# One bias matmul of 384 columns per image in place of two of 192 in a vision tower's patch embedding

**Profile.** The page is one execution under the profiler, slowest core; times in us unless marked ns, Lnnn a source line. Parts: engine busy times, 40 slices in busy tenths (PEclk is TensorE's granted clock), DMA queues, the critical chain, the costliest instruction groups (busy, mean ns, idle before and its releaser), DMA issues.

```text
span 4657.3 us, 126372 instructions
## 1 busy us (share of the span) xinstructions
PE 4409.7 (95%) x40576; PEld 3577.2 (77%) x40576; DVE 3072.0 (66%) x7502; ACT 2391.4 (51%) x4414; POOL 1881.4 (40%) x3092
## 2 busy tenths in 40 slices
PE   4899999999999999999999999999999999999996
PEld 3677777877877877877777877877787877877874
DVE  3566666767666667667667766666667667666753
ACT  1454555555554555555555555555555555555552
POOL 3343433434433433434433433433444434433431
PEclk7899999999999999999999999999999999999997
DMA  3455555555555555555555555555555555555542
GB/s 65 84 94 98 97 98 97 102 98 99 102 96 94 101 100 98 102 98 99 95 99 97 102 100 95 100 99 93 100 101 95 102 101 96 101 100 97 101 81 43
DMA packets 512581, 444.65 MB, mean 95 GB/s; under 512 B 117695, under 2 KB 487495, under 8 KB 512528
## 3 DMA queue, kind: packets, MB, share of 16 engines
q1 hardware_dynamic: 468816, 337.76, 42.0%
q0 software_dynamic: 32768, 101.88, 11.3%
q10 hardware_dynamic: 10944, 4.33, 0.7%
HBM read 143.28 MB, written 21.80 MB: 35 GB/s over the span
## 4 chain that ended last, share of the span: by engine, by line
PE 78%; DVE 8%; issue 5%; ACT 3%; POOL 2%; SPq 1%; DMA 1%; ACTq 0%; POOLq 0%; DVEq 0%
PE ps L568 11%; PE ps L769 11%; PE ps L721 9%; PE ps L748 9%; PE ps L638 6%; PE ps L618 4%; PE ps L627 4%; PE ps L702 3%; ACT P L1022 2%; PE ps L673 2%; PE ps L682 2%; PE ps L683 2%; PE ps L603 2%; DVE mx L1214 2%; PE ps L594 2%
## 5 line engine op out<-in xcount | busy, mean ns | idle before, releaser
L1214 DVE TENSOR_REDUCE mx<-ps 98x4 f32<-98x788 f32 (+2 forms) x1536 | 1294.9, 868 | 507.4 <-PE ps L721 504.1
L1022 ACT ACTIVATE P<-ps 99x788 f32<-99x788 f32 (+2 forms) x1536 | 1087.9, 743 | 412.3 <-PE ps L748 388.5
L721 PE MATMUL ps<-Ks,Qs 96*98 96x197 bf16 (+2 forms) x6144 | 720.9, 244 | 48.9 <-ACT P L1022 24.7
L418 POOL CAST parts<-rest 128x396 bf16<-128x396 f32 x384 | 198.4, 517 | 1385.5 <-DVE rest L1207 1385.4
L748 PEld LDWEIGHTS ps<-Qs,Ks 99*99 99x99 bf16 (+1 forms) x6144 | 542.3, 126 | 209.1 <-issue 102.7
L748 PE MATMUL ps<-Qs,Ks 99*99 99x197 bf16 (+2 forms) x6144 | 673.2, 243 | 11.6 <-DVE mx L1214 2.5
L769 PE MATMUL ps<-P,V 128*32 128x197 f32 x12288 | 611.5, 317 | 15.0 <-POOL P L455 14.3
L721 PEld LDWEIGHTS ps<-Ks,Qs 96*99 96x99 bf16 (+1 forms) x6144 | 555.8, 128 | 90.6 <-ACT P L1022 34.1
L568 PE MATMUL ps<-w_s,xb 128*98 128x192 f32 x3072 | 591.1, 343 | 0.0
L568 PEld LDWEIGHTS ps<-w_s,xb 128*98 128x98 f32 x3072 | 548.1, 258 | 1.1
L987 ACT ACTIVATE parts<-ps 128x396 bf16<-128x396 f32 x384 | 192.6, 502 | 529.6 <-PE ps L683 354.1
(11 more groups left out here) (107 smaller groups left out, 6629.4 us busy)
## 6 DMA issues: line engine op xcount, KB each, us to landing
Qs<-parts SPq DMA_DIRECT2D x768, 99.0 KB, 3.5
Ks<-parts SPq DMA_DIRECT2D x768, 99.0 KB, 3.7
xb<-in_x POOLq DMA_DIRECT2D x384, 196.0 KB, 4.2
Qs<-parts SPq DMA_DIRECT2D x768, 49.5 KB, 3.5
Ks<-parts SPq DMA_DIRECT2D x768, 49.5 KB, 3.3
packed<-O SPq DMA_DIRECT2D x512, 74.2 KB, 2.6
spread<-inv_dram SPq DMA_DIRECT2D x512, 74.2 KB, 2.4
xb<-in_x POOLq DMA_DIRECT2D x128, 189.0 KB, 4.6
```

The lines of the kernel that those rows point to most:

```text
L721: mm = pe.matmul(dst, Qs[s][0:SR, hd, tile_cols(2 * b + a)], Ks[s][0:SR, hd, image_cols(b, 0, keys)], start=(s == 1), stop=True, skip_grou ...
L1022: nc.scalar.activation(dst, score_slot(z, ROWS[a], lo, TOK - lo), ACT.Exp, scale=SCALE).then_inc(exp_done[s].sem, 1)
L1214: dve.tensor_reduce(mx[0:ROWS[a], b, a, GH * g:GH * (g + 1)].rearrange("p (k h) -> p k h", k=2), score_slot(z, ROWS[a], 0, keys), AX_X, AL ...
```

**Starting point.**

| | before |
|---|---|
| time, median of 3 runs | 4671.45 us (4667.93 to 4684.93) |
| profiled execution, time | 4658.95 us |
| profiled execution, span | 4657.3 us |
| TensorE matmul, busy | 4409.7 us (95%), 40576 instructions |
| TensorE weight load, busy | 3577.2 us (77%), 40576 instructions |
| VectorE, busy | 3072.0 us (66%) |
| ScalarE, busy | 2391.4 us (51%) |
| GpSimd, busy | 1881.4 us (40%) |
| patch matmuls (L568), busy | 591.1 us, 3072 instructions, mean 343 ns |
| their weight loads (L568), busy | 548.1 us, mean 258 ns |

**Computes.**

```python
def _L0_tok_ref(x, W1, b1, ln_w, ln_b, W2, b2):
    ...
    patches = _patchify(x)
    h = jnp.einsum('bnd,de->bne', patches, W1) + b1
    mu = jnp.mean(h, axis=-1, keepdims=True)
    var = jnp.mean(jnp.square(h - mu), axis=-1, keepdims=True)
    h = (h - mu) * jax.lax.rsqrt(var + EPS) * ln_w + ln_b
    h = jax.nn.gelu(h, approximate=False)
    return jnp.einsum('bnd,de->bne', h, W2) + b2
...
h = _L0_tok_ref(x, L0_tok_W1, ...)
h = jnp.concatenate([cls_tok per image, h], axis=1)
h = h + _L0_attn_ref(_layernorm(h), ...)
h = h + _L0_ffn_ref(_layernorm(h), ...)
```

**Change tried.** For the first tile of an image one bias matmul of 384 columns writes the bias over both tiles: its moving operand is `b1_s`, read twice through a broadcast of stride 0. The second tile's call has no bias matmul, and its float32 matmuls add to what the first tile's call has written.

```diff
                 dst = ps[0:HALF, 6 + b, a * D:(a + 1) * D]
-                pe.matmul(dst, ones_b[:, :], b1_s[:, :], start=True, stop=False)
+                if a == 0:
+                    both = ps[0:HALF, 6 + b, 0:2 * D].rearrange("p (a d) -> p a d", a=2)
+                    pe.matmul(both, ones_b[:, :], b1_s[:, :].unsqueeze(1).to_broadcast([65, 2, D]),
+                              start=True, stop=False, skip_group_check=True)
                 for q in range(STEPS):
                     mm = pe.matmul(dst, xb[:, b, 7 * a:7 * a + 7, q:q + PATCH * (GRID - 1) + 1:PATCH],
-                                   w1_s[:, q, :], start=False, stop=(q == STEPS - 1))
+                                   w1_s[:, q, :], start=False, stop=(q == STEPS - 1), skip_group_check=True)
                 if a == 1:
                     mm.then_inc(patch_mm.sem, 1)
```

**After the run.** Run time stayed within half a per cent, down by 0.29%.

| | before | after |
|---|---|---|
| median of 22 runs each | 4674.15 us (4659.27 to 4707.16) | 4666.75 us (4645.74 to 4682.15) |
| ratio, 95% interval | | 0.9971 (0.9957 to 0.9985) |
| profiled execution, span | 4657.3 us | 4654.1 us |
| TensorE matmul, busy | 4409.7 us, 40576 instructions | 4397.2 us, 40448 instructions |
| TensorE weight load, busy | 3577.2 us | 3566.1 us |

The ratio is worth 13.6 us (0.0029 x 4674), with its interval 7 to 20 us; the two medians lie 7.4 us apart, the means of the same runs 12.5 us. So the times are compared over many runs, and the traces are read for single steps.

A forecast was written before the change was run, and what follows sets the result against it. TensorE was taken to set the time; at most 17 us could go, but two excesses of 0.08 us a pair gave 5 us over 64 pairs. Forecast 4667 us, about 4 us gained; 8 in 10 between 4651 and 4683 us.

The forecast's parts named there:

- removed work on TensorE, so many us: TensorE's bias steps: of four bias matmuls a pair two go, at most 0.27 us a pair, 17 us over 64 pairs.
- What stays is the same number of columns, at 0.08 us per 192: Bias matmuls: 2 x 384 columns replace 4 x 192; bare streaming of 192 takes 0.08 us, two steps of 384 0.32 to 0.34.
- Two excesses of 0.04 us a pair: Bias steps on TensorE: next matmul starts 0.12 us after the bias, 0.04 above bare streaming; two a pair, 5 us over 64.
- The feared side: Second tiles' first patch matmul loses cover for its weight load: 0.12 us exposed at both, 15 us lost, time 4687 us.
- The work moved delays nothing that is not given back: Bias work moved from second tile to first: 0.08 us within the same pair; first tile already held the wait for the bank.

**Why the prediction held for the time and missed the cause.**

The prediction was 4667 us, a gain of 4 us, nine chances in ten that the time stays within 0.5%. The median came out at 4666.75 us, and the ratio of 0.9971 (0.9957 to 0.9985) lies within 0.5%. That the median met the forecast to a microsecond is luck: by the ratio the gain is 13.6 us, three times what was forecast, and it came another way.

- **The main cause is one that the prediction did not have.** VectorE's add of epsilon to the variance was held up by a causal select of GpSimd that started 4 to 26 ns ahead of it: about 545 ns in place of 170, in 51 of 55 turns before and in 13 after. GpSimd's power waited for the add, and TensorE's product with V for the select behind that; that step fell from 422 to 237 ns. With the bias left as it was and only the select put off by one small memset, the kernel took 0.9973 and, in a second run, 0.9968 (0.9953 to 0.9983) of the time before: the whole gain by the ratio (at equal granted clock an estimated 8 and 13 us). With the bias merged and the add delayed so that it was blocked in 52 of 55 turns, it took 0.9997 (0.9980 to 1.0013) on the same chip, where the unchanged kernel run as a control gave 1.0010. The sum "removed work on TensorE, so many us" had no term for a race of two other engines.
- **One result seems to stand against it.** On a second chip the kernel with the merged bias and the blocked add came out at 0.9958 (0.9940 to 0.9975), and one with the merged bias and no blocked add at 0.9958 too. But the runs of the first had a higher granted clock of TensorE (0.9816 on the mean against 0.9803), and the time falls by some 5 us for each 0.001 of it; at equal clock the kernel without the collision is 8 us (4 to 12) faster, an estimate from a straight line through these runs. What stays open is the merged bias's own part, with the add blocked: 4 us (1 to 7) on the first chip and 12 us (8 to 16) on the second, at equal clock.
- **"What stays is the same number of columns, at 0.08 us per 192" was wrong.** The columns moved to the first tiles cost 4 ns at one image and nothing at the other: with a bias of 192 columns there, and none in the second tiles, the four distances around the bias were 412, 460, 546 and 325 ns, with 384 columns 416, 460, 546 and 325. Ahead of a float32 matmul a short bias matmul does not cost its own columns: the pixel matmul behind it took 241 to 248 ns in place of some 170, and behind the longer bias 165 to 168. That the weight load of the pixels, which streams nearly all the time there, fills this time is the likely reason and was only argued. The Trainium skill, TensorE: Matmul & The Clock Gate, section Step-by-step: what each phase is for, says that the next tile's weights load while this tile's matmul runs; the trace agrees as far as the overlap goes: in one tile of the unchanged kernel the first weight load of the pixels ran from 2007.47 to 2007.72 us, and the record of the bias matmul from 2007.43 to 2007.71.
- **"Two excesses of 0.04 us a pair" was mis-sized and misplaced.** TensorE saves 129 ns a pair, in the second tiles alone (47 and 86 ns); of the two slots in which the excess was seen, one, the second image's first tile, gave nothing at all (546 ns before and after). That would be 8.3 us. It does not all arrive: 21 ns go at TensorE's first product behind the GELU and 23 ns at a score, and by the median steps of a turn, the wait for the transfers of queries and keys left out, 62 ns a turn are left when the add is blocked (68,638 ns before, 68,576 after), 4 us over 64 turns. By their ratio the runs with the blocked add on the first chip allow from a gain of 9 us to a loss of 6.
- **The feared side did happen and was paid for.** Where the second tile lost the bias as cover, behind two short transposes, its first pixel matmul took 322 ns in place of 248; the removed bias step of 121 ns outweighed it. The other second tile lost nothing (240 ns before and after).
- **"The work moved delays nothing that is not given back" was right**: no wait for a PSUM bank appeared at the first tile.

**What to carry to other kernels.**

In a full pipeline an edit of a few ns on one engine can decide which of two other engines goes first and which is held up, turn after turn; before pricing a small change, look in the trace for operations whose durations fall into two groups (here 170 and some 545 ns) and see what runs beside the long ones. Such a race is better settled on purpose, by moving one of the two by 50 ns, than left to the next edit. Before two ratios within a per cent are called equal or unequal, set the granted clock of their runs beside them: here 0.0013 of it hid 8 us. And price a short matmul ahead of a slow-loading one by the distance from the matmul ahead of it to the second one behind it, not by its own step.

**What the runs showed of the hardware.**

- An add of 99 x 2 values on VectorE that starts 4 to 20 ns after a GpSimd select of 98 x 392 takes 541 to 555 ns and ends some 22 ns after the select; one that starts 1 ns after it or earlier takes 170 ns, and the select itself takes some 540 ns either way. A memset of GpSimd that by its record ran at the add's start did not block it. The border is not one of recorded starts: with another VectorE operation just ahead of the add, starts 3 to 14 ns after the select were not blocked (156 or 157 ns) and starts from 17 ns on were.
- The distance over a bf16 bias matmul and the first of the float32 matmuls behind it is the same for 192 and 384 columns (328 and 332 ns in one place, 369 and 369 in the other, as the sum of the two steps).
- The landing of a queue of 24 transfers, which the first scores of a pair wait for, varies so much that TensorE's step there takes from 0.16 to 2.6 us within one run, and by 0.25 us on the mean between two runs of one kernel.
- The time of a run goes with TensorE's mean granted clock: some 5 us for each 0.001 in 29 runs of the kernel before (0.973 to 0.982). In its profile the six falls to 1.2 GHz in the middle of the run each came within 2 us of the end of a wait of 1.6 to 2.2 us.
- The kernel before took 4646.92 us on one chip (23 runs, mean granted clock 0.9804), and on another 4674.59 and 4666.18 us (29 runs each, 0.9780 and 0.9786). The clock explains about half of that difference by the line above; what explains the rest is not shown.
